# A recurrent scan in which the scaling of the new state by its routing weight becomes two VectorE operations instead of one

### Which function is being tuned?

```python
def step(S, inp):                        # S: batch x 4 blocks x 32 x 32
    logits_t, k_t, v_t, beta_t, q_t = inp
    ...
    retrieved = jnp.einsum('bnij,bnj->bni', S, kn)
    delta = v_t - retrieved
    outer = delta[..., :, None] * kn[..., None, :]
    S_upd = jnp.tanh(beta_t[..., None] * S + outer)
    w = uw[..., None, None]              # routing weight, zero for two of four blocks
    S_new = (1.0 - w) * S + w * S_upd
    Sq = jnp.einsum('bnij,bj->bni', S_new, q_t)
    ...
S_final, outs = jax.lax.scan(step, S0, ...)
```

### Which lines change?

The one multiplication of 128 x 1024 elements over a half's two PSUM banks becomes two of 128 x 512, that of b first and then that of a. Each waits only for its own tangent. The weights are the same, read in two parts of four slots; the semaphore for the new state is raised by the second alone.

```diff
                     def scaled(t, r, X):
-                        dve.wait_ge(tanh_ready, t * 4 + (2 * X + 2 + PRIMED))
-                        nc.vector.tensor_tensor(grouped(new_half(X)), grouped(new_half(X)), weight(r, 0, X),
-                                                ALU.mult).then_inc(scaled_ready, 1)
+                        for n, a in enumerate((1, 0)):
+                            unit = (at(a, X).start - 2 * X * UNIT) // UNIT
+                            dve.wait_ge(tanh_ready, t * 4 + (2 * X + 1 + n + PRIMED))
+                            ins = nc.vector.tensor_tensor(grouped(NEW[a][X]), grouped(NEW[a][X]),
+                                                          weight(r, 0, X)[:, 4 * unit:4 * unit + 4], ALU.mult)
+                        ins.then_inc(scaled_ready, 1)
```

### What did one profiled run look like?

The page is one execution under the profiler, slowest core; times in us unless marked ns, Lnnn a source line. Parts: engine busy times, 40 slices in busy tenths (PEclk is TensorE's granted clock), DMA queues, the critical chain, the costliest instruction groups (busy, mean ns, idle before and its releaser), DMA issues. The chain is left out here.

```text
span 1687.9 us, 38136 instructions
## 1 busy us (share of the span) xinstructions
PE 1483.5 (88%) x13273; PEld 1001.1 (59%) x13273; DVE 1416.2 (84%) x2265; ACT 813.8 (48%) x1464; POOL 1189.0 (70%) x852
## 2 busy tenths in 40 slices
PE   7999999839888888888888888889888888599796
PEld 5676766515555555555555555555555555367695
DVE  3777776557999999999999999998999999488796
ACT  1454554513444444444444444444444444367685
POOL 6554550016888888888888888887888888576364
PEclk9999999968999999999999999998999999799898
DMA  3244333346465546546554655654565463252006
GB/s 131 70 100 113 86 106 93 99 111 129 101 123 109 98 109 129 104 115 123 106 101 109 129 103 115 122 99 104 115 109 106 112 117 88 61 145 82 2 2 225
DMA packets 160553, 177.29 MB, mean 105 GB/s; under 512 B 76540, under 2 KB 134006, under 8 KB 150794
## 3 DMA queue, kind: packets, MB, share of 16 engines
q1 hardware_dynamic: 150906, 167.09, 44.6%
q10 hardware_dynamic: 4368, 6.97, 1.5%
q0 software_dynamic: 5120, 1.05, 0.5%
HBM read 138.76 MB, written 48.73 MB: 111 GB/s over the span
## 5 line engine op out<-in xcount | busy, mean ns | idle before, releaser
L839 POOL TENSOR_TENSOR keep<-S,route 128x1024 f32<-128x1024 f32 x286 | 561.6, 1964 | 0.0
L938 PE MATMUL ps<-delta,KV 16*128 16x128 f32 x4608 | 415.0, 296 | 80.1 <-ACT ps L866 63.5
L836 POOL TENSOR_TENSOR decayed<-S,brep 128x512 f32<-128x512 f32 x286 | 370.6, 1296 | 162.0 <-DVE S L1008 162.0
L938 PEld LDWEIGHTS ps<-delta,KV 16*128 16x128 f32 x4608 | 312.7, 187 | 271.9 <-issue 197.7
L870 ACT ACTIVATE ps<-ps 128x512 f32<-128x512 f32 x288 | 167.6, 582 | 471.4 <-PE ps L938 468.2
L1008 DVE TENSOR_TENSOR S<-ps,keep 128x1024 f32<-128x1024 f32 x288 | 352.8, 1225 | 26.8 <-DVE ps L1002 0.5
L1002 DVE TENSOR_TENSOR ps<-ps,route 128x1024 f32<-128x1024 f32 x288 | 352.1, 1223 | 1.6 <-ACT ps L872 1.5
L866 ACT ACTIVATE ps<-decayed 128x512 f32<-128x512 f32 x288 | 173.3, 602 | 127.1 <-POOL decayed L836 99.8
L909 PE MATMUL ps<-S,held 128*32 128x128 f32 x4640 | 202.0, 292 | 35.5 <-DVE S L1008 12.1
L926 PE MATMUL ps<-zero 128*128 128x512 bf16 x576 | 224.7, 390 | 0.7 <-ACT ps L872 0.7
L992 DVE TENSOR_TENSOR ps<-ps,S 128x512 f32<-128x512 f32 x288 | 202.7, 704 | 15.9 <-PE ps L926 5.7
(11 more groups left out here) (183 smaller groups left out, 1688.8 us busy)
## 6 DMA issues: line engine op xcount, KB each, us to landing
brep<-beta_dram SPq DMA_DIRECT2D x280, 256.0 KB, 4.9
kvb_dram<-opb SPq DMA_DIRECT2D x144, 96.0 KB
route<-route_dram SPq DMA_DIRECT2D x72, 128.0 KB, 2.7
parts_dram<-wtok_sb SPq DMA_DIRECT2D x36, 192.0 KB, 3.8
keyT_dram<-kT SPq DMA_DIRECT2D x18, 256.0 KB, 2.7
KV<-kvb_dram SPq DMA_DIRECT2D x288, 16.0 KB
KV<-kvb_dram SPq DMA_DIRECT2D x36, 128.0 KB
held<-keyT_dram SPq DMA_DIRECT2D x72, 64.0 KB
```

What stands on the lines that cost most here:

```text
L836: nc.gpsimd.tensor_tensor(decayed[:, X], S[:, at(1, X)], brep[:, (r // 2) % 2, r % 2, X * UNIT:(X + 1) * UNIT], ALU.mult).then_inc(decayed ...
L839: nc.gpsimd.tensor_tensor(grouped(keep[:, of_half(X)]), grouped(S[:, of_half(X)]), weight(r, 1, X), ALU.mult).then_inc(keep_ready, 1)
L938: mm = nc.tensor.matmul(ARG[a][X][:, u * P:(u + 1) * P], KV[32 * c:32 * c + 16, r // TG, r % TG, 2 * X + m, :], delta[32 * c:32 * c + 16, ...
```

### How fast was the old version?

| | |
|---|---|
| median of 3 runs | 1687.0 us |
| profiled execution | 1689.72 us, span 1687.9 us |
| granted TensorE clock, mean | 0.968 |
| PE busy | 1483.5 us (88%) |
| DVE busy | 1416.2 us (84%) |
| POOL busy | 1189.0 us (70%) |
| ACT busy | 813.8 us (48%) |

### What was predicted before the run?

VectorE's chain of decay, residual, scaling and new state was taken to bound the scan. One more operation adds about 0.10 us per half step: 288 x 0.10 = 29 us; 1687 + 29 = 1716 us, range 1703 to 1728.

### Did it help?

The changed kernel takes 1727.75 us in the median of 4 runs, against 1686.65 us (median of 4) before: 2.4% slower by the medians. Its runs do not agree with each other: 1705.02, 1721.98, 1733.52 and 1740.68 us, while those of before lie between 1684.8 and 1687.79. The profile was taken in the fastest run.

A forecast was written before the change was run, and what follows sets the result against it.

The forecast's parts named there:

- the term that it had: In the scan on VectorE: the fixed part of one more operation, about 0.10 us per half step, 288 x 0.10 = 29 us.
- VectorE's chain sets the period of the scan: Scan half step: decay, residual, scaling and new state fill 3.57 us of about 3.7 on VectorE.
- starting b early gains nothing: At the scaling: second tangent ends at 905.40, VectorE is in the residual until 905.53; tangent waits total 1.5 us.
- one more operation adds 0.10 us to each half step, 29 us in all: Split scaling in the scan: 1.33 us instead of 1.22, all on the path, over 288 half steps.
- its sum 2 x 0.70 less an overlap of 0.08: Split scaling on VectorE: two 512-element operations cost 1.41 us, neighbours overlap by 0.08, making 1.33 instead of 1.22.
- the change costs only what it adds on VectorE: Whole kernel: 1687 us plus only the second operation's 29 us gives 1716 us.
- the kernel's other path, over GpSimd, ScalarE and the outer product: Scan path through decayed, seed, outer product, tangents, within 0.05 to 0.1 us of the period; about 1678 us; faster 0.03.
- The 0.03 us that the forecast gave for this case: Scan half step: shortening by starting b early if the other path were the limit, to about 1678 us; faster 0.03.

### Why the prediction landed in its range, and where its steps missed

The forecast was slower, 1716 us with a range of 1703 to 1728; measured were 1727.75 us, at the very edge. Its mechanism was right for less than half of what was measured, and it did not see the other part. That the time still fell in the range was luck: the term that it had was too large by 11 us, and the one that it left out was worth 23.

- **That VectorE's chain sets the period of the scan, and starting b early gains nothing: right at full clock.** VectorE is in the residual until after both tangents (scaling pair at 901.32, tangent of a done at 901.16), and its whole wait for tangents is 0.8 us in 288 half steps. Making both halves wait for the second tangent left the half step at full clock at 3.77 us, against 3.76 with two waits.

- **That one more operation adds 0.10 us to each half step, 29 us in all: right in kind, too large.** It measured 0.063 us (3.764 against 3.701 us), 18 us in the scan. The step that failed was its sum 2 x 0.70 less an overlap of 0.08: the halves take 0.690 us and not the 0.704 of the decay that was used as a stand-in, and two of them make a record of 1.29 us, so they overlap by 0.09. The Trainium skill, page "VectorE: DVE Perf Modes", section "The DRAIN you can't avoid", has a VectorE operation hold up the next until its pipeline has emptied, unless that next one is not held and starts earlier; the trace agrees with the exception, 1.29 us where two in a row without overlap would be 1.38.

- **That the change costs only what it adds on VectorE: wrong, and this is the larger part of the outcome.** Of the 41.1 us between the medians, 18 are the second operation, and the other 23 are put down to TensorE's clock (over the two fastest of the four runs, ratio 1.0152, the loss is 26 us and this part 8). The longer half step leaves TensorE waiting 0.19 us for the state between outer product and retrieve, where it was 0.09 before (outer product done at 904.27, retrieve at 904.36); the profile counts 54.2 us of idle time ahead of the retrieves in place of 35.5. And from time to time the granted clock falls from 1.00 to 0.50 for two or three half steps, which then take up to 5.7 us in place of 3.75. The forecast put nothing for that. How often it happens differs from run to run, and so the runs spread: over ten runs of the changed kernel from 1705.02 us at a mean clock of 0.970 to 1743.89 us at 0.937, some 11 to 12 us for each 0.01.

- **What shows it is a matmul that computes nothing.** One zero matmul of 512 columns put into TensorE's idle time in each half step of the changed kernel left VectorE's half step at 3.77 us and gave 1707.49 us (1702.11 to 1709.52, clock 0.968 to 0.974), that is 18 us above the kernel before on that chip (1689.56). The same addition to the kernel before gave 1681.97 us, so with it on both sides the change costs 25.5 us: 18.7 by the longer half step, and the rest in part by a few long half steps that remain. A 0.44 us pause of VectorE left TensorE idle for 0.54 us in the kernel before with and without the zero matmul; without it the clock fell behind the pause, with it the clock stayed at 1.00. In the other direction, a VectorE operation of 8 elements ahead of the unsplit scaling lengthened the half step by 0.16 us, which is worth 46 us, and the kernel took 1990.81 us at a clock of 0.80 to 0.81; with the zero matmul added it was back at 1759.49 us. That pair is the weaker evidence, since the small operation also stood still for some 1.5 us behind a GpSimd operation in 58 of its 146 long half steps, and in 15 of 25 with the zero matmul.

- **That the kernel's other path, over GpSimd, ScalarE and the outer product, might be the true limit and the change faster: ruled out.** Had it been, nothing added to VectorE ahead of the scaling could have lengthened the half step by its full spacing, as the 8-element operation did at full clock (scaling 0.50 us behind the residual's start for 0.34, half step 3.86 us for 3.70). The 0.03 us that the forecast gave for this case stand on no row.

Main cause, then: one more VectorE operation in the chain that sets the scan's period (0.063 us x 287 = 18 us), and TensorE's clock, which the added idle time makes fall (23 us of the median, from nothing more than before in the run of 1705.02 us to 36 in that of 1740.68). The Trainium skill, page "TensorE: Matmul & The Clock Gate", section "A second HAM failure mode: psum-queue depth-cycling", says that a kernel in which TensorE idles briefly between groups of matmuls can swing between the two levels of the clock. The traces agree: 1.00 and 0.50 alternate here, behind idle times of 0.2 to 0.3 us that are spread over every half step.

What stays open: why the kernel with both halves behind the second tangent had still more falls (1745.08 us median, 55 long half steps in a run of 1777.4 us) than the change itself (1727.75 and 1719.15 us) with the same half step. No run put them side by side, so the early start of b may still be worth something through the number of falls. Nor did a run look for what sets off the 0.44 us pause of VectorE, which the kernel before has once in its scan and the changed one three times.

### What carries over to other kernels?

When an engine paces a loop and TensorE fits into it with little idle time, price a delay twice: once as the delay, and once by what TensorE's extra idle time does to its clock. Here 0.063 us in each half step cost 18 us directly and 23 through the clock. A kernel whose runs spread by 36 us, as here, while the one before spreads by 3 beside it, may be telling of the clock: line the times up with the mean granted clock before explaining the median. And where the clock is the loss, a cheap matmul in the idle time can pay for itself, as it did even in the kernel before (1681.97 for 1689.56 us).

### What did the runs show of the hardware that was not expected?

- A VectorE multiplication of 128x8 elements between two larger ones took 0.16 us of the engine's order, while cutting one of 1024 elements in two cost 0.063: here the smallest operation was the worst hidden.
- The same 128x8 operation took 1.74 and 1.82 us in place of 0.23 when it started while a GpSimd operation of 128x1024 was running, and ended 0.02 to 0.03 us behind that. It reads two tensors from SBUF, where the changed kernel's scalings read one from PSUM and one from SBUF, and none of them took more than 0.70 us. Whoever adds a small operation as a probe should look at its own length first: it disturbed more than it was meant to.
- The number of falls reacted steeply: with a half step of 3.76 to 3.77 us at full clock, 10, 11 and 55 of 287 half steps were long in three traces, where before had 7 at 3.70. In the changed kernel a fall came behind half steps whose waits for the state were only 0.17 to 0.25 us.
- In the kernel before, a TensorE idle time of 0.54 us was followed by 13 us at the low level; with the zero matmul added, the same idle time came (at 1151.50 us) and no fall behind it.
